# First batch of a gated state-space and expert block: low halves of the shared weights, z and the convolution taps on VectorE

## The chip, the core and the metric

The kernel runs on one core of a Trainium2 chip. The metric is the device time of one execution in microseconds, the median of several runs. TensorE does the matrix products, VectorE, ScalarE and GpSimd the elementwise work, and SyncE (SP) issues most of the transfers. Each engine works through its own list of instructions in order and waits on semaphores for the others.

## What is computed

The input x has 4 batches of 512 rows and 512 columns. Each batch goes through a gated state-space layer driven by a context, and then through a layer of experts; both are added to x with a gate.

```python
# state-space part; hidden = context (512 x 256), z = layernorm(x)
x = einsum('ed,bld->bel', in_proj_w, hidden)
u = silu(conv_4_taps(x, conv_w) + conv_b)
dt_lo, Bm, Cm = split(einsum('ke,bel->bkl', x_proj_w, u))
delta = softplus(einsum('er,brl->bel', dt_proj_w, dt_lo) + dt_proj_b)
state = state * exp(delta * A) + (delta * u) * Bm      # scan over 512 rows, 16 states
y = (sum_n state * Cm + D * u) * silu(z)
x1 = x + tanh(g_xattn) * y
# expert part; h = layernorm(x1)
out = (silu(h @ Ws1) * (h @ Wsg)) @ Ws2                # shared expert
for e in range(7):                                     # routed, weights w_e from a top-3 softmax
    out += (silu(h @ W1[e]) * (h @ Wg[e])) @ W2[e] * w_e
return x1 + tanh(g_ffn) * out
```

## The kernel before

All tiles have 128 partitions; a matrix of 512 x 512 is four tiles of 128 x 512 (T = 4). An expert is a *step*: four up products, four gate products and the down products, 32 steps in all (8 for each of 4 batches). Step 0 of a batch is the shared expert, the others are routed. For precision each product is made of three: every operand is split into a rounded high half and a low half that is the difference, and high x high, high x low and low x high are added. ScalarE makes the high halves of weights (`split_hi`, L1004) and of h (L1019); GpSimd makes the low halves (`split_up`, `h_low`, `split_gate`, `split_down`, L1621 to L1642). In the first batch weights are loaded as they are, split, used and stored split; the later batches load the split halves again. The first shared expert has its own helper, `first_low` on GpSimd (L1613), which runs for the up weights after the scan and for gate and down weights once the normed x1 is there.

The first batch's state-space part runs alone, the parts of the other batches are spread over the expert steps of the batch before. Its order: convolution (ScalarE tap 3, VectorE taps 0 to 2), x-projection, dt, on VectorE the carry of the softplus (`front_carry`, one tile after another), its sum (`front_delta`), delta times u (`front_du`), then for 16 states a multiplication by B (`bmul`, L1284) and a scan (`scan`, L1293), while ScalarE makes the decays and TensorE turns the states to rows and adds them up. z is normed by GpSimd (L1691). After the scan VectorE makes y (L1346), x1 (L1361) and its norm (L1340), TensorE turns it, and `x_low` (L1389) makes the low half of x in columns.

Then `batch(0, 1)` begins with the shared step, in which the front of batch 1 is made as well. On VectorE `step_` calls `between(p)` with the numbers p = 0 to 11 around its four h products (p = 2j before and 2j + 1 behind product j, L1460) and its four accumulations. In the first batch the taps 0 and 1 of batch 1 stand at p = 0, ahead of the first h product, tap 2 at p = 1, the z statistics at p = 3, z at p = 6. On ScalarE `up` does for each j the SiLU of the up product, a weight split, the high half of h, another weight split, and then `after(j)`: for j = 0 the four SiLUs of batch 1's u (`front_silu`) and the router's columns, for j = 1 the router's rows. TensorE waits at the gate product j for `h_made`, which VectorE raises with h product j - 1 (there is one bank for gate products), and after the second gate product for ScalarE's copy of the router's columns. SP loads and stores in one list: next up weights, stores of the split up weights, next gate weights, stores, next down weights, stores, each behind the low halves of the weights that it replaces or stores; `split_hi` waits for the load of the new weights and for the store of the old halves.

Of the kernel before, what the change touches and what calls it, by code (L numbers as in the profile page):

```python
# [17 lines left out]
F32 = mybir.dt.float32  # L18
# [10 lines left out]
def gated_block(nc, t, out):  # L29
# [22 lines left out]
    with ExitStack() as ctx:  # L52
# [183 lines left out]
        def half(w, j, low):  # L236

            part = w_split[w][:, j, low * DI:(low + 1) * DI]
            return part.rearrange("p (k c) -> p k c", k=T) if w < 2 else part
# [587 lines left out]
        def _(act):  # L827
# [208 lines left out]
            def shared_step(b, m=None):  # L1036

                def between(j):
                    if j == 2 and m is not None:
                        scale_u(m)  # L1040
                    if j == 3 and m is not None:
                        front_dt(m, 0)
                        front_init(m, 1)
                        router_exp(b)

                def after(j):
                    if j == 0:
                        if m is not None:
                            front_silu(m)
                        router_columns(b)  # L1050
                    if j == 1:
                        router_rows(b)
                    if m is None:
                        return
                    if j == 2:
                        front_xd(m)
                        front_init(m, 0)
                    if j == 3:
                        front_dt(m, 1)
                        front_ccols(m)  # L1060
                        for et in range(2, T):
                            front_dt(m, et)
                            front_init(m, et)
                        front_ln(m, range(T))
                        table(ACT.Silu)

                up(STEPS * b, between, first_round(STEPS * b), after)
                if first_round(STEPS * b):
                    down(STEPS * b)
# [109 lines left out]
        def _(dve):  # L1179
# [135 lines left out]
            def slot(m, n, r):  # L1315
# [6 lines left out]
                if n < DS:  # L1322
                    (bmul if r % 2 == 0 else scan)(m, n, r // 2)

            def first_mean_and_var(h):

                two = slice(2 * h, 2 * h + 2)
                dve.wait_ge(x2stat, 2 * h + 2)
                dve.memset(pause[:], 0.0)
                for i in (2 * h, 2 * h + 1):  # L1330
                    last = dve.bn_aggr(mv[:, i, :], bn[:, i, :])
                last.then_inc(mv_done, 1)
                dve.wait_ge(mv_done, 2 + h)
                dve.tensor_scalar(var_eps[:, two], mv[:, two, 1], EPS, None, ALU.add).then_inc(first_var, 1)
# [158 lines left out]
            dve.wait_ge(setup_v, 4)  # L1493
            for et in range(T):
                dve.tensor_scalar(diag_D[:, et, :], ident[:], D_col[:, et:et + 1], None, ALU.mult).then_inc(diag_made, 1)
            for et in range(T):
                front_carry(0, (et,))
            front_delta(0)
            front_du(0)
            bmul(0, 0, 0)  # L1500
# [4 lines left out]
            for n in range(1, DS):  # L1505
                if n >= 2:
                    bank, before = mid(0, sum_place(0, n - 2, T - 1))
                    dve.wait_ge(mid_done[bank], before + 1)
                for h in range(2):
                    bmul(0, n, h)  # L1510
                for h in range(2):
                    scan(0, n, h)
            for h in range(2):
                first_make_y(2 * h)
                if h:
                    first_mean_and_var(0)
                residual_add(0, 2 * h)
                first_make_y(2 * h + 1)
                residual_stats(0, 2 * h)
                residual_add(0, 2 * h + 1)  # L1520
                residual_stats(0, 2 * h + 1)
# [3 lines left out]
            def batch(b, m):  # L1525
                if b == 0:
                    x_low(0)

                def shared(p):
                    late = 1 if b == 0 else 0  # L1530
                    if late and p == 0:
                        front_conv(m, range(DC - 2))
                    if p == late:
                        front_conv(m, (DC - 2,))
# [68 lines left out]
        def _(pool):  # L1603
# [6 lines left out]
                pool.wait_ge(first_var, h + 1)  # L1610
                pool.tensor_tensor(rstd[:, two], var_eps[:, two], minus_half[:, two], ALU.pow).then_inc(first_rstd, 1)

            def first_low(w, tiles):  # L1613

                hi, lo = ((w1h, w1l), (wgh, wgl), (w2h, w2l))[w]
                for j in tiles:
                    raw = w_raw[w][:, :, j * P:(j + 1) * P] if w < 2 else w_raw[w][:, j]
                    pool.wait_ge(hi, j + 1)
                    pool.tensor_tensor(half(w, j, 1), raw, half(w, j, 0).bitcast(F32), ALU.subtract).then_inc(lo, 1)

            def split_up(step, j):  # L1621
                pool.wait_ge(w1h, T * step + j + 1)
# [63 lines left out]

            pool.wait_ge(setup_v, 1)
            power(zvar, zrstd, 0)
            pool.wait_ge(zrstd, 1)
            for i in range(T):  # L1690
                pool.tensor_scalar(dA[1][:, i, :], dA[1][:, i, :], mv[:, i, 0:1], rstd[:, i:i + 1],  # L1691
                                   ALU.subtract, ALU.mult).then_inc(zn_ready, 1)
            pool.wait_ge(scan_done, 2 * DS)
            first_low(0, range(T))
            first_power(0)
            first_power(1)
            pool.wait_ge(x2_ready, T)
            first_low(1, range(T))
            first_low(2, range(T))
            batch(0, 1)  # L1700
            for b in range(1, NB - 1):
                batch(b, b + 1)
# [39 lines left out]
```

## Time and profile before

| | us |
|---|---|
| median of three runs | 1356.34 |
| lowest, highest | 1356.17, 1358.11 |
| profiled execution | 1357.95 |
| its span | 1356.2 |
| TensorE matmul busy | 1311.2 (97%) |
| VectorE busy | 969.5 (71%) |
| ScalarE busy | 620.9 (46%) |
| GpSimd busy | 614.6 (45%) |

The span runs from the first instruction to the last; some time lies around it. The chain of the work that ended last gives TensorE 83% and VectorE 12%. Shares over the whole span say little here, as the stages differ: start and front to 46 us, the first batch's scan to about 147, y and norm to 162, the shared step of the first batch to 212, then its routed steps, then the other batches.

### The profile page before, as it was taken

The numbers are of one execution on the slowest core, as the hardware profiler recorded it, in microseconds if no ns is written. First come the engines' busy times: TensorE is split into PE (matmuls) and PEld (weight loads), VectorE is DVE, ScalarE is ACT, GpSimd is POOL, SyncE is SP. The second block draws the span as 40 slices with busy tenths as digits, with TensorE's granted clock in tenths as the row PEclk, the third lists the DMA queues.
The fourth block names the chain that finished last, engine by engine and source line by source line (L and its number), as shares of the span: only waits on it lengthen the run. The fifth ranks groups of instructions, "written<-read, shape, count | busy, mean of one in ns | idle before, by whom it ended". The sixth has DMA issues, their size and how long they took to land.

```text
span 1356.2 us, 17560 instructions
## 1 busy us (share of the span) xinstructions
PE 1311.2 (97%) x5994; PEld 1034.8 (76%) x5994; DVE 969.5 (71%) x1066; ACT 620.9 (46%) x1013; POOL 614.6 (45%) x337
## 2 busy tenths in 40 slices
PE   8799989999999999999999999999999999999999
PEld 4455668777777787888887878888887888888887
DVE  7999867899999776699999666699998623111111
ACT  6788566666565345554454235555443121111111
POOL 2000465788898411467667511666677411111111
PEclk8899989999999999999999999999999999999999
DMA  6211576776667755555556756655554665555562
GB/s 224 78 55 63 210 304 248 275 268 236 221 245 266 290 202 192 195 181 182 175 201 210 279 190 207 200 204 191 174 183 163 217 217 186 186 186 186 186 190 88
DMA packets 92588, 269.69 MB, mean 199 GB/s; under 512 B 11664, under 2 KB 11792, under 8 KB 92128
## 3 DMA queue, kind: packets, MB, share of 16 engines
q1 hardware_dynamic: 87200, 261.54, 56.1%
q10 hardware_dynamic: 5312, 7.16, 1.5%
q8 instruction: 45, 0.74, 0.2%
q14 instruction: 31, 0.25, 0.1%
HBM read 210.73 MB, written 57.93 MB: 198 GB/s over the span
## 4 chain that ended last, share of the span: by engine, by line
PE 83%; DVE 12%; issue 3%; ACT 1%; DMA 0%; POOL 0%; DVEq 0%; ACTq 0%; POOLq 0%
PE ps_hg L528 24%; PE ps_h L528 20%; PE ps_y L528 15%; PE ps_y L709 8%; DVE st L1293 6%; PE ps_mid L607 6%; PE ps_h L597 2%; DVE u L1188 1%; DVE y_rows L1304 1%; PE ps_mid L569 1%; PE ps_y L551 1%; PE ps_hg L597 1%; PE ps_y L597 1%; DVE st L1284 1%; PE ps_y L607 1%
## 5 line engine op out<-in xcount | busy, mean ns | idle before, releaser
L1629 POOL TENSOR_TENSOR h_lo<-h_tmp,h_hi 128x512 fp32r<-128x512 f32 x128 | 236.7, 1853 | 480.9 <-ACT h_hi L1019 418.1
L528 PE MATMUL ps_hg<-x_hi,wg_split 128*128 128x512 f32 x1024 | 345.6, 399 | 4.4 <-DVE h_tmp L1460 4.4
L528 PE MATMUL ps_h<-x_hi,w_split 128*128 128x512 f32 x1024 | 343.2, 397 | 0.5 <-DVE x_lo L1389 0.3
L1293 DVE TENSOR_TENSOR_SCAN st<-dA,st 128x1024 f32<-128x1024 f32 x128 | 327.0, 2564 | 0.0
L1460 DVE TENSOR_TENSOR h_tmp<-h_tmp,ps_hg 128x512 f32<-128x512 f32 x128 | 88.0, 687 | 266.6 <-PE ps_hg L528 262.6
L528 PE MATMUL ps_y<-w_split,h_hi 128*128 128x512 f32 x1024 | 254.0, 395 | 0.0
L1019 ACT ACTIVATE h_hi<-h_tmp 128x512 fp32r<-128x512 f32 x128 | 80.7, 630 | 339.4 <-DVE h_tmp L1460 339.4
L528 PEld LDWEIGHTS ps_hg<-x_hi,wg_split 128*128 128x128 f32 x1024 | 194.1, 190 | 45.1 <-issue 5.1
L528 PEld LDWEIGHTS ps_h<-x_hi,w_split 128*128 128x128 f32 x1024 | 192.2, 188 | 41.4 <-issue 1.8
L528 PEld LDWEIGHTS ps_y<-w_split,h_hi 128*128 128x128 f32 x1024 | 188.5, 188 | 37.9
L1013 ACT ACTIVATE h_tmp<-ps_h 128x512 f32<-128x512 f32 x128 | 76.2, 595 | 280.4 <-PE ps_h L528 279.6
L528 PE MATMUL ps_hg<-x_lo,wg_split 128*128 128x512 f32 x512 | 201.0, 393 | 0.0
L528 PE MATMUL ps_h<-x_lo,w_split 128*128 128x512 f32 x508 | 197.9, 390 | 0.0
L1284 DVE TENSOR_TENSOR st<-u,b_all 128x1024 f32<-128x1024 f32 x128 | 187.7, 1476 | 0.3 <-PE ps_mid L607 0.2
L944 ACT ACTIVATE dA<-delta,neg_A 128x511 f32<-128x511 f32 x256 | 162.8, 708 | 6.3 <-DVE dA L1234 3.5
L607 PEld LDWEIGHTS ps_mid<-ident,st 128*128 128x128 f32 x748 | 90.8, 141 | 59.1 <-issue 24.4
L709 PE MATMUL ps_y<-w_split,h_lo 128*128 128x512 f32 x512 | 134.3, 394 | 0.0
L607 PE MATMUL ps_mid<-ident,st 128*128 128x128 f32 x748 | 112.3, 275 | 21.7 <-DVE st L1293 21.7
L1453 DVE SCALAR_TENSOR_TENSOR acc<-ps_y,coef,acc 128x512 f32<-128x512 f32 x112 | 82.5, 737 | 69.6 <-PE ps_y L709 69.6
L1650 POOL TENSOR_TENSOR st<-st,wg_raw 128x512 f32<-128x512 f32 x48 | 94.5, 1990 | 47.1 <-DVE st L1293 47.1
L528 PEld LDWEIGHTS ps_hg<-x_lo,wg_split 128*128 128x128 f32 x512 | 97.4, 190 | 19.0
L709 PEld LDWEIGHTS ps_y<-w_split,h_lo 128*128 128x128 f32 x512 | 94.6, 188 | 20.8 <-POOL h_lo L1629 1.7
(162 smaller groups left out, 1338.6 us busy)
## 6 DMA issues: line engine op xcount, KB each, us to landing
w_split<-split_scratch SPq DMA_DIRECT2D x192, 512.0 KB, 5.4
wg_split<-split_scratch SPq DMA_DIRECT2D x96, 512.0 KB, 4.6
split_scratch<-w_split SPq DMA_DIRECT2D x64, 512.0 KB, 4.4
b_all<-xd_scratch SPq DMA_DIRECT2D x64, 256.0 KB, 4.1
split_scratch<-wg_split SPq DMA_DIRECT2D x32, 512.0 KB, 3.1
w_raw<-in_W_dram SPq DMA_DIRECT2D x14, 1024.0 KB, 7.8
wg_raw<-in_Wg_dram SPq DMA_DIRECT2D x7, 1024.0 KB, 9.8
dA<-in_x_dram SPq DMA_DIRECT2D x4, 1024.0 KB, 7.2
```

Of the source, the lines that this page charges most:

```text
L528: mm = pe.matmul(out_, lhs[a], rhs[c], start=first and q == 0, stop=last and q == len(sides) - 1)
L607: mm = pe.transpose(ps_mid[bank][:, et * P:(et + 1) * P], st[n % 2][:, et, i * P:(i + 1) * P], ident[:])
L709: mm = pe.matmul(ps_y[i % 3][:], h_lo[:, j, i * P:(i + 1) * P], half(2, j, 0), start=False, stop=j == T - 1)
L944: act.activation(dA[odd][:, et, 1:L], delta[:, et, 1:L], ACT.Exp, scale=neg_A[:, et, n:n + 1]).then_inc(da_ready, 1)
L1013: act.activation(h_tmp[j % 2][:], ps_h1[j % 2][:], ACT.Silu).then_inc(t_done, 1)
L1019: act.activation(h_hi[:, j, :], h_tmp[j % 2][:], ACT.Copy).then_inc(hh_ready, 1)
L1284: dve.tensor_tensor(st[odd][:, two], u[:, two], b_all[odd][:].rearrange("p (a l) -> p a l", a=1).broadcast_to([P, 2, L]), ALU.mult).then_i ...
L1293: dve.tensor_tensor_scan(flat[1], flat[0], flat[1], 0.0, ALU.mult, ALU.add).then_inc(scan_done, 1)
L1453: dve.scalar_tensor_tensor(out=acc[:, i, :], in0=ps_y[i % 3][:], scalar=scale, in1=before[:, i, :], op0=ALU.mult, op1=ALU.add).then_inc(ac ...
L1460: dve.tensor_tensor(h_tmp[j % 2][:], h_tmp[j % 2][:], ps_hg[:], ALU.mult).then_inc(h_made, 1)
L1629: pool.tensor_tensor(h_lo[:, j, :], h_tmp[j % 2][:], h_hi[:, j, :].bitcast(F32), ALU.subtract).then_inc(hl_ready, 1)
L1650: pool.tensor_tensor(st[odd][:, et, :], st[odd][:, et, :], c_all[used % 2], ALU.mult).then_inc(col_scaled, 1)
```

## The change

z of the first batch is normed by VectorE, ahead of the carry, and the carry runs in two pairs of tiles in place of four single ones. The low halves of the shared up weights are made by VectorE between the last scan and the first y, those of the shared down weights by VectorE after `x_low`; GpSimd keeps the gate's. All three of VectorE's convolution taps of batch 1 stand at p = 1, behind the first h product. ScalarE makes the SiLUs of batch 1's u behind the router's rows (j = 1) and no longer ahead of its columns (j = 0).

```diff
                 def after(j):          # ScalarE, shared step
                     if j == 0:
-                        if m is not None:
+                        if m is not None and late(m):
                             front_silu(m)
                         router_columns(b)
                     if j == 1:
                         router_rows(b)
+                        if m is not None and not late(m):
+                            front_silu(m)
...
+            def first_up_low():        # VectorE
+                for j in range(T):
+                    dve.wait_ge(w1h, j + 1)
+                    dve.tensor_tensor(half(0, j, 1), w_raw[0][:, :, j * P:(j + 1) * P], half(0, j, 0).bitcast(F32),
+                                      ALU.subtract).then_inc(w1l, 1)
+            def first_down_low():
+                for j in range(T):
+                    dve.wait_ge(w2h, j + 1)
+                    dve.tensor_tensor(half(2, j, 1), w_raw[2][:, j], half(2, j, 0).bitcast(F32),
+                                      ALU.subtract).then_inc(w2l, 1)
...
-            for et in range(T):
-                front_carry(0, (et,))
+            front_zn(0)
+            front_carry(0, (0, 1))
+            front_carry(0, (2, 3))
             front_delta(0)
...
                     scan(0, n, h)
+            first_up_low()
             for h in range(2):
                 first_make_y(2 * h)
...
                 if b == 0:
                     x_low(0)
+                    first_down_low()
...
                     late = 1 if b == 0 else 0
-                    if late and p == 0:
+                    if late and p == late:
                         front_conv(m, range(DC - 2))
                     if p == late:
                         front_conv(m, (DC - 2,))
...
             pool.wait_ge(setup_v, 1)   # GpSimd
             power(zvar, zrstd, 0)
-            pool.wait_ge(zrstd, 1)
-            for i in range(T):
-                pool.tensor_scalar(dA[1][:, i, :], dA[1][:, i, :], mv[:, i, 0:1], rstd[:, i:i + 1],
-                                   ALU.subtract, ALU.mult).then_inc(zn_ready, 1)
-            pool.wait_ge(scan_done, 2 * DS)
-            first_low(0, range(T))
             first_power(0)
             first_power(1)
             pool.wait_ge(x2_ready, T)
-            first_low(1, range(T))
-            first_low(2, range(T))
+            first_gate_low()
```

`front_zn` is the helper that the other batches use already (L1224); `first_gate_low` is `first_low` for the gate weights alone.

## Rows read from the trace of the kernel before

**Rows 1.** Busy by engine in stretches; columns: stretch, length, busy (count), PEclk, DMA, GB/s.
```profile
46.00:147.00 101.00, 96.87 (x398) 55.41 (x399) 99.63 (x60) 86.28 (x144) 1.06 (x1) 0.97 0.24 80
...
183.00:215.00 32.00, 31.86 (x147) 24.58 (x146) 23.11 (x47) 26.62 (x47) 13.15 (x11) 1.00 0.65 244
```

**Rows 2.** Timeline, z and carry; columns: start, length, engine, line, operation, tiles, count.
```profile
25.30 9.04 POOL L1691 TENSOR_SCALAR dA<-dA,mv,rstd 128x512 f32<-128x512 f32 x4
...
34.21 2.49 DVE L1262 TENSOR_TENSOR delta<-delta,st 128x512 f32<-128x512 f32 x4
...
193.79 1.92 DVE L1224 TENSOR_SCALAR dA<-dA,mv,rstd 128x512 f32<-128x512 f32 x4
...
207.72 0.75 DVE L1247 TENSOR_SCALAR st<-dA 128x512 f32<-128x512 f32 x2
...
210.79 0.74 DVE L1453 SCALAR_TENSOR_TENSOR acc<-ps_y,gate_tanh,z 128x512 f32<-128x512 f32 x1
```

**Rows 3.** Timeline, end of the scan and first y, VectorE and GpSimd.
```profile
141.41 4.45 DVE L1293 TENSOR_TENSOR_SCAN st<-dA,st 128x1024 f32<-128x1024 f32 x2
...
145.94 4.95 POOL L1619 TENSOR_TENSOR w_split<-w_raw,w_split 128x512 fp32r<-128x512 f32 x4 [111.61 <-DVE st L1293]
...
149.09 0.75 DVE L1346 SCALAR_TENSOR_TENSOR y_rows<-ps_h,gate_tanh,z 128x512 f32<-128x512 f32 x1 [3.23 <-PE ps_h L597]
149.94 1.50 DVE L1361 TENSOR_TENSOR z<-y_rows,delta 128x512 f32<-128x512 f32 x1
```

**Rows 4.** Gate halves, taps before step 0, busy beside them, taps next batch.
```profile
160.84 5.94 POOL L1619 TENSOR_TENSOR wg_split<-wg_raw,wg_split 128x512 fp32r<-128x512 f32 x4 [1.11 <-DVE st L1340]
...
163.07 12.70 DVE L1188 SCALAR_TENSOR_TENSOR u<-dA,conv_w,u 128x509 f32<-128x509 f32 x8
...
163.07:175.77 12.70, 9.96 (x44) 7.82 (x42) 12.70 (x10) 3.00 (x5) 12.16 (x8) 0.97 0.57 203
...
489.40 8.01 DVE L1188 SCALAR_TENSOR_TENSOR u<-dA,conv_w,u 128x509 f32<-128x509 f32 x12
```

**Rows 5.** Timeline of TensorE in the shared step of the first batch.
```profile
172.64 0.39 PE L528 MATMUL ps_h<-x_hi,w_split 128*128 128x512 f32 x1
176.52 0.77 PE L528 MATMUL ps_hg<-x_hi,wg_split 128*128 128x512 f32 x1 [3.49 <-DVE h_tmp L1460]
...
182.27 0.66 PE L649 MATMUL ps_mid<-ident,xdbl 128*128 128x128 f32 x4 [0.29 <-ACT xdbl L991]
...
185.31 0.39 PE L528 MATMUL ps_h<-x_hi,w_split 128*128 128x512 f32 x1
...
192.05 0.48 PE L528 MATMUL ps_h<-x_hi,w_split 128*128 128x512 f32 x1
```

**Rows 6.** Timeline of ScalarE and VectorE in the same step.
```profile
177.46 1.13 ACT L865 ACTIVATE u<-u 128x512 f32<-128x512 f32 x2
...
182.72 0.69 DVE L1460 TENSOR_TENSOR h_tmp<-h_tmp,ps_hg 128x512 f32<-128x512 f32 x1 [1.65 <-ACT h_tmp L1013]
...
185.73 0.60 ACT L1013 ACTIVATE h_tmp<-ps_h 128x512 f32<-128x512 f32 x1 [1.03 <-PE ps_h L528]
...
186.75 2.55 ACT L890 ACTIVATE st<-u,D_col 128x512 f32<-128x512 f32 x4
```

**Rows 7.** SP's stores, and transfers' landing (issued 167.2 to 167.6, 176.6 to 177.2).
```profile
167.34 2.83 SPq L394 DMA_DIRECT2D split_scratch<-wg_split  x4
...
split_scratch<-wg_split SPq DMA_DIRECT2D x1, 512.0 KB, 7.0
...
split_scratch<-w_split SPq DMA_DIRECT2D x1, 512.0 KB, 11.0
```

**Rows 8.** A shorter TensorE wait, and the granted clock (PEclk) in two stretches.
```profile
39.96 1.14 PE L584 MATMUL ps_mid<-ident,dA 128*128 128x128 f32 x8 [2.69 <-ACT z L874]
...
40.00:42.00 2.00, 2.00 (x11) 1.39 (x12) 2.00 (x3) 1.47 (x3) 0.00 (x0) 1.00 0.13 49
...
176.50:181.40 4.90, 4.88 (x12) 3.79 (x12) 4.57 (x4) 3.02 (x6) 3.42 (x2) 0.50 1.04 386
```

More of the change, by code:

```diff
@@ L1611, in first_power, with first_gate_low @@
                 pool.tensor_tensor(rstd[:, two], var_eps[:, two], minus_half[:, two], ALU.pow).then_inc(first_rstd, 1)
[L1613 to L1619, printed above, removed]
+            def first_gate_low():
+                for j in range(T):
+                    pool.wait_ge(wgh, j + 1)
+                    pool.tensor_tensor(half(1, j, 1), w_raw[1][:, :, j * P:(j + 1) * P], half(1, j, 0).bitcast(F32),
+                                       ALU.subtract).then_inc(wgl, 1)
             def split_up(step, j):
```

## Prediction

> **What bounds the kernel now.** I read the busy times by stage first, then the waits between the engines, then the order of the instructions from 143 to 216 us, one engine at a time. The stages differ. In the scan of the first batch (46 to 147 us) VectorE is busy for 99.63 of 101 us, TensorE for 96.87 [rows 1]: VectorE paces it, so work taken from VectorE ahead of this loop moves all of the loop. Between the scan and the first expert step VectorE makes y, the residual and the norm one after another, and TensorE only keeps warm. From 162 us TensorE sets the pace: from 183 to 215 us it is busy for 31.86 of 32 us [rows 1]. The one large hole lies between, at 173.03: TensorE has ended the second up product (last matmul 172.64, 0.39 long) and waits 3.49 us for VectorE's first h product [rows 5], because eight convolution taps stand ahead of that product on VectorE and take 12.70 us [rows 4]. After the hole the granted clock is at 0.50, that is 1.2 of 2.4 GHz, for the next 4.9 us [rows 8], so the twelve matmuls of the second gate product take 5.75 us from 176.52 to 182.27 [rows 5], where twelve of the third up product need 2.9 (182.7 to 185.5, about 0.23 each) [rows 5].
>
> The profiled execution took 1357.95 us with a span of 1356.2; the median of the three runs is 1356.34. The sum is made against the profiled execution and taken off the median as it is; the two differ by 1.6 us, less than what this kernel's measurement can tell from no change (about 0.2%, 2.7 us).
>
> **z by VectorE.** GpSimd's four subtract-and-scale instructions, 9.04 us beside VectorE's carry [rows 2], go away. VectorE does them in 1.92 us, the price of the same four for the second batch [rows 2]. Their wait for GpSimd's reciprocal root, with the carry and all else of VectorE queued behind, ends where GpSimd's own four began on it, at 25.30; they end at 27.3; the carry runs in two pairs, each 3.07 us when GpSimd is still (207.72 to 210.79) [rows 2], so to 33.4. The sum after it, which began at 34.21 [rows 2], begins 0.8 earlier by this; for waits on ScalarE that two pairs feel and four single tiles don't I take **0.7**. Bounds: 0 (the carry is not faster without GpSimd beside it and the pairs just pay for z) and 0.8. VectorE paces the loop behind it, so 0.7 arrives at the end of the scan.
>
> **Up weights' low halves.** Four subtractions of two SBUF tiles: 2.49 us, as four of that shape at 34.21 [rows 2]. They go between the last scan (ends 145.86) and the first y (149.09), where VectorE waits 3.23 us for TensorE [rows 3]. That wait covers them with 0.7 to spare; were the cover gone, they would cost 2.5. GpSimd's own four (4.95 us from 145.94) [rows 3] no longer run into the first residual addition, which took 1.50 us [rows 3] where 0.68 is a subtraction of that shape alone (2.49 by four has them 0.62 apart) [rows 2]. The y chain is in order on VectorE, so this gives **0.8** (bounds 0 and 0.9). SP's load of the next up weights and its four stores, which wait for these halves, go out earlier; nothing waits for them. So step 0 begins 1.5 us earlier; all times below are in the clock of before, less 1.5.
>
> **Down weights' low halves and the taps.** GpSimd now makes only the gate's halves ahead of step 0; they start at 160.84 - 1.5 = 159.3 [rows 4]. VectorE ends x_lo at 161.6 (163.07 - 1.5) [rows 4] and makes the four down halves, 2.5 us alone; the rounded halves they wait for were made by ScalarE during the scan. A GpSimd instruction that runs beside such work costs VectorE more: the eight taps needed 12.70 us with GpSimd busy for 12.16 us of them, seven whole instructions and the end of an eighth [rows 4]; twelve taps of the second batch took 8.01 us, 0.67 each [rows 4]. So (12.70 - 8 x 0.67) / 7 = 1.05 us for each GpSimd instruction. With three beside them (two gate halves and the first half of the next up weights) the down halves end at 161.6 + 2.5 + 3.15 = 167.2. The first gate product ends at 168.4 - 1.5 = 166.9: 172.64 + 0.23, less twelve and eight matmuls (up and router) of 0.23, plus the 0.17 until the last one's end [rows 5]. So the halves hold the first h product up by 0.3; it runs 167.2 to 167.9 (0.69) [rows 6], and TensorE wants it at 171.4. The wait at 173.03 is gone.
>
> Now all twelve taps stand behind the first h product and ahead of the second: 8.0 us, plus 1.05 for each of GpSimd's three instructions that are released in that time (low part of h, the gate's and the next up half of the next step; the fourth, the low part of the second h, needs the product behind the taps): 11.2. They end at 179.1, the second h product at 179.8. TensorE has by then done the second gate product at full clock (171.4 to 174.1) and the router's rows and third up product (3.4 us, 182.27 to 185.70) [rows 5] at 177.5, and waits for the second h product until 179.9: **a wait of 2.4 us takes the place of the 3.49**. Behind the taps on VectorE stand that product, the z statistics and the third product; behind the product on ScalarE its rounding, a weight split, the router's rows and the four SiLUs of u, 1.13 us for two [rows 6], which no longer stand before the router's columns.
>
> Does this wait bring the clock down? A wait of 2.69 us at 37.3 us did not: the eight transposes behind it ran in 1.14 us and the granted clock was 1.00 [rows 8]; the one of 3.49 did. I take no fall. Then the third gate product ends at 182.6, where before it ended at 185.5 + 2.75 = 188.3. The x-projection and the transposes of u times D needed 3.8 us from there to the fourth up product at 192.05 [rows 5], so 186.4; but u times D on ScalarE now begins later against the second h product: 186.75 against 182.72 [rows 6], less 1.0 us of waiting for TensorE in between (at 185.73), plus 2.1 for the four SiLUs, so 179.1 + 5.1 + 2.55 = 186.8 at its end [rows 6], and the fourth up product starts at 187.0. **Before 192.05, after 187.0: 5.1 us**, of which 1.5 come from the two edits ahead. From there the order is that of before on every engine.
>
> The Trainium skill (SBUF — State Buffer, Who interferes with whom) says that a VectorE instruction with two SBUF inputs and a GpSimd instruction that reads SBUF exclude each other, and that the one issued second blocks until the first is done. By that rule a GpSimd instruction between two taps costs its whole 1.24 us (4.95 by four) [rows 3] and not the 1.05 of the row: six of them make 1.1 us, and the forecast would be 1352.3.
>
> **ScalarE and the queues.** SP issues the load of the next gate weights once the gate halves are done, and then, from 167.34 [rows 7], the stores of the halves; 1.4 us earlier now. ScalarE's split of those weights must wait for the first of these stores, which landed 7.0 us after its issue [rows 7]; before, ScalarE came to it only behind the first h product, past 176. Now it comes at 168.6 and stands until about 172.9, with the router's columns (two operations, 1.1 us) and the second SiLU behind it. TensorE wants the columns at 174.1 and the SiLU's end is wanted by VectorE at 179.1, so it just fits: nothing, with 3 us at the SiLU in hand and none at the columns. The load of the down weights goes out some 5 us earlier, behind those stores in the same queue.
>
> **Forecast:** 1356.3 - 5.1 = **1351.2 us** (1352.9 for the profiled execution). Its own range, from the bounds of 0 to 1.7 for the two edits ahead and one GpSimd instruction more or less: 1350.2 to 1352.8.
>
> **Rivals.**
> - *The clock falls in the new wait.* 2.4 us lies between no wait and the 3.49 that did it, and the clock fell inside that one, not at its end. Then the third gate product takes 5.4 instead of 2.7, u times D is hidden, and the fourth up product starts at 179.9 + 5.4 + 3.8 = 189.1: 2.9 us gained, **1353.4**. The Trainium skill (TensorE: Matmul & The Clock Gate, Part 1) has the throttled level as the default and activity as what releases it; by that rule every hole is a risk, and the hole of 2.69 speaks against it here.
> - *GpSimd stays out of the way.* Were its three instructions done before or after the taps, these end at 176, TensorE waits for nothing, and the fourth up product starts at 184.0: 8 us gained, **1348.3**. For it: ScalarE holds two of the three back. Against: they are released while the taps still run.
> - *Nothing arrives.* The 5 us could be lost in the batch's later steps, where VectorE and TensorE wait for each other in turn; then **1355.5 to 1356.3**. Against it: no transfer appears in the chain of waits from 195 us on, so what is earlier at 192 has nothing fixed to wait for.
> - *Slower: ScalarE stands at the gate split.* If the store lands later than 7.0 us, the router's columns and with them the third up product are late. At 11.0 us, the latest store of this stretch [rows 7], ScalarE is free of it at 177.5 and TensorE has a hole of 4 us at 174.1, with the clock down: gain about 1.4. Each further us costs one: from 12.4 us it is slower than before, at 16 us **1360**. Against it: the queue is as empty as it was before.
>
> **How the numbers follow.** Forecast 0.45, fallen clock 0.28, GpSimd out of the way 0.10, nothing arrives 0.10, slower 0.07. Left out of the range may be the slower case and the parts of the third and fourth beyond it: 1348.3 to 1354.8. Faster by over 0.2% (below 1353.6) is nearly all of the forecast, the third case and a little over half of the second: 0.43 + 0.10 + 0.15 = 0.68; the slower case by over 0.2% 0.06; the rest, 0.26, within.
>
> **What would show it.** The first scan some 0.7 us earlier; the first residual addition 0.68 and not 1.50; no TensorE wait before the second gate product, one of 2 to 3 us before the third, its twelve matmuls 0.23 apart (forecast) or 0.43 (fallen clock); the taps 11 us long with three GpSimd instructions in them; ScalarE's first gate split starting near 173. A train of taps near 8 or above 14 us, or a hole at the router's rows, would make the prediction wrong.

## Result and profile after

The changed kernel takes **1351.41 us** (median of six runs, 1350.34 to 1354.48) against 1356.38 (1355.55 to 1358.11, six runs): ratio 0.9963, 95% interval 0.9950 to 0.9975, so 5.0 us less (3.4 to 6.8). The forecast was 1351.2, and 1352.9 for the profiled execution. That execution of after is the slowest of its six, 1354.48 us with a span of 1352.7; its page has GpSimd down by 19 us and VectorE up by 2 with twelve more instructions:

```profile
span 1352.7 us, 17559 instructions
PE 1309.0 (97%) x5994; PEld 1032.0 (76%) x5994; DVE 971.6 (72%) x1078; ACT 620.6 (46%) x1013; POOL 595.2 (44%) x325
```

VectorE of after from the first z to the second h product (timeline: start, length, engine, line, operation, out<-in, count, idle time ahead and who ended it). It answers to [rows 2 to 4, 6].

```profile
26.11 0.88 DVE L1510 TENSOR_SCALAR diag_D<-ident,D_col 128x128 f32<-128x128 f32 x4
26.90 1.91 DVE L1226 TENSOR_SCALAR dA<-dA,mv,rstd 128x512 f32<-128x512 f32 x4
...
34.88 1.29 DVE L1264 TENSOR_TENSOR delta<-delta,st 128x512 f32<-128x512 f32 x2
...
147.26 2.47 DVE L1331 TENSOR_TENSOR w_split<-w_raw,w_split 128x512 fp32r<-128x512 f32 x4
150.80 0.75 DVE L1361 SCALAR_TENSOR_TENSOR y_rows<-ps_h,gate_tanh,z 128x512 f32<-128x512 f32 x1 [1.06 <-PE ps_h L597]
152.02 0.69 DVE L1376 TENSOR_TENSOR z<-y_rows,delta 128x512 f32<-128x512 f32 x1 [0.47 <-DVE y_rows L1361]
...
161.95 1.28 DVE L1404 TENSOR_TENSOR x_lo<-ps_mid,x_hi 128x512 fp32r<-128x512 f32 x2
...
164.34 5.98 DVE L1337 TENSOR_TENSOR w_split<-w_raw,w_split 128x512 fp32r<-128x512 f32 x4
170.24 0.68 DVE L1475 TENSOR_TENSOR h_tmp<-h_tmp,ps_hg 128x512 f32<-128x512 f32 x1
170.84 11.12 DVE L1190 SCALAR_TENSOR_TENSOR u<-dA,conv_w,u 128x509 f32<-128x509 f32 x12
181.88 0.68 DVE L1475 TENSOR_TENSOR h_tmp<-h_tmp,ps_hg 128x512 f32<-128x512 f32 x1
```

TensorE, ScalarE and the clock of after in the shared step, which answers to [rows 5 to 8] (timelines of the two engines, then a stretch with its length, busy times, granted clock, DMA share and GB/s):

```profile
177.21 0.66 PE L649 MATMUL ps_mid<-ident,xdbl 128*128 128x128 f32 x4 [0.21 <-ACT xdbl L991]
182.71 0.47 PE L528 MATMUL ps_hg<-x_hi,wg_split 128*128 128x512 f32 x1 [2.07 <-DVE h_tmp L1475]
185.52 3.59 PE L569 MATMUL ps_mid<-u,xproj_w 128*80 128x512 f32 x8
189.53 0.47 PE L528 MATMUL ps_h<-x_hi,w_split 128*128 128x512 f32 x1
193.21 0.48 PE L576 MATMUL ps_mid<-dt_x,dt_w 80*128 80x512 f32 x1 [0.69 <-DVE dt_x L1243]
...
176.05 0.63 ACT L1004 ACTIVATE wg_split<-wg_raw 128x512 fp32r<-128x512 f32 x1 [4.46 <-DMA split_scratch<-wg_split]
186.83 2.56 ACT L890 ACTIVATE st<-u,D_col 128x512 f32<-128x512 f32 x4
190.32 0.59 ACT L905 ACTIVATE dt_x<-ps_mid 80x512 fp32r<-80x512 f32 x1
...
182.70:186.10 3.40, 3.39 (x14) 2.59 (x15) 3.10 (x10) 3.40 (x8) 2.69 (x3) 1.00 1.02 418
```

The wait of 3.49 us is gone, one of 2.07 stands before the third gate product, and the clock stays at 1.00 behind it.

Subtracting the same rows of the two profiled executions gives where the 3.5 us between the two spans come from:

| from | to | before, length | after, length | difference |
|---|---|---|---|---|
| start of the span | diag_D on VectorE | 24.45 | 26.11 | +1.66 |
| diag_D | sum behind the carry | 9.76 | 8.77 | -0.99 |
| that sum | first y (the scan's loop) | 114.88 | 115.92 | +1.04 |
| first y | first `x_low` | 11.58 | 11.15 | -0.43 |
| first `x_low` | fourth up product on TensorE | 31.38 | 27.58 | -3.80 |
| fourth up product | fifth h product (218.32, 216.70) | 26.27 | 27.17 | +0.90 |
| fifth | 89th h product (1017.54, 1016.88) | 799.22 | 800.18 | +0.96 |
| 89th | 91st h product (1032.60, 1029.12) | 15.06 | 12.24 | -2.82 |

The first and third rows are no work of the change. The start hangs on the first weights and the clock: the first matmul on them starts at 6.44 us in before and 6.94 in after, and the matmuls behind it come 0.43 us apart from 8.0 us on in before, from 10.5 on in after (0.85 apart until then). The other profiled executions below, with and without the edits, have diag_D at 23.5 to 24.6 and the loop at 114.4 to 115.7. Start and loop together are thus 2.6 to 3.8 us longer than in these, which accounts for the 3.1 us that this execution lies above its own median.

The sixth row belongs to this execution too: from the fourth up product to the fifth h product all the other kernels' profiles, before's included, have 26.2 to 26.4 us. The last row is the surprise. Late in batch 3, before has a hole that after lacks. VectorE, TensorE and the clock of before (timelines; then a stretch with its length, busy times, granted clock):

```profile
1023.33 0.69 DVE L1460 TENSOR_TENSOR h_tmp<-h_tmp,ps_hg 128x512 f32<-128x512 f32 x1 [1.78 <-PE ps_hg L528]
1023.94 3.43 DVE L1293 TENSOR_TENSOR_SCAN st<-dA,st 128x1024 f32<-128x1024 f32 x1
...
1027.50 0.65 PE L607 MATMUL ps_mid<-ident,st 128*128 128x128 f32 x4 [1.91 <-DVE st L1293]
...
1028.00:1030.00 2.00, 2.00 (x8) 1.56 (x7) 1.53 (x1) 0.00 (x0) 2.00 (x2) 0.59 0.45 180
```

The h product begins 0.35 us later than TensorE allows (it waited 1.78 us where the same product of after waited 1.44), so the scan behind it runs into GpSimd's work: the scan takes 3.43 us and GpSimd's two instructions beside it (`st<-st,wg_raw`) 2.54, where after, in time, has 2.52 for the scan and 4.50 for the two. TensorE waits 1.91 instead of 0.65, and the clock falls. With the taps alone (below) the same hole of 1.91 comes without a fall, and this last row is 13.48 us there: the hole is worth 1.2 us, the fall 1.6 more.

### The profile page after: what moved, and what is told of

The parts are those of the page before. It is cut to its first block, busy times and chain, and to the rows that moved or that the text cites. A ratio compares the mean times of both kernels' runs of the same rounds, so it can differ in the third digit from the quotient of the medians.

```text
span 1352.7 us, 17559 instructions
## 1 busy us (share of the span) xinstructions
PE 1309.0 (97%) x5994; PEld 1032.0 (76%) x5994; DVE 971.6 (72%) x1078; ACT 620.6 (46%) x1013; POOL 595.2 (44%) x325
## 4 chain that ended last, share of the span: by engine, by line
PE 81%; DVE 13%; issue 3%; ACT 2%; DMA 0%; POOL 0%; DVEq 0%; ACTq 0%; POOLq 0%
PE ps_hg L528 24%; PE ps_h L528 20%; PE ps_y L528 15%; PE ps_y L709 8%; DVE st L1295 7%; PE ps_mid L607 5%; PE ps_h L597 2%; DVE y_rows L1306 1%; DVE st L1286 1%; PE ps_hg L597 1%; PE ps_y L597 1%; PE ps_y L551 1%; PE ps_mid L569 1%; ACT dA L944 1%; DVE u L1190 1%
```

## The experiments

The theory on record: the moved work gains 5.1 us up to the fourth up product, GpSimd's instructions cost the taps 1.05 each, the wait of 2 us leaves the clock up, and nothing behind it changes. Rivals: z and the up halves bring nothing to the total; the clock falls; the gain is GpSimd's. Medians, and ratios to before with their 95% intervals:

| run | median us | ratio |
|---|---|---|
| e_taps_only | 1356.11 | 0.9995 (0.9986 to 1.0004) |
| e_z_only | 1354.05 | 0.9978 (0.9969 to 0.9987) |
| e_up_only | 1354.41 | 0.9980 (0.9971 to 0.9989) |
| e_z_back | 1351.48 | 0.9958 (0.9942 to 0.9975) |
| e_silu_back | 1354.45 | 0.9981 (0.9972 to 0.9991) |
| e_down_back | 1352.91 | 0.9971 (0.9959 to 0.9984) |
| e_longer_wait | 1351.89 | 0.9963 (0.9949 to 0.9977) |
| e_pool_hold | 1347.51 | 0.9932 (0.9918 to 0.9945) |
| e_before_pad2 | 1355.06 | 0.9986 (0.9977 to 0.9995) |
| e_before_pad12 | 1355.61 | 0.9991 (0.9982 to 1.0000) |
| e_after_pad8 | 1349.90 | 0.9953 (0.9939 to 0.9967) |
| e_hold_pad8 | 1346.31 | 0.9925 (0.9911 to 0.9938) |

**One part alone, on the kernel before.** The taps with the SiLUs; z with the paired carry; the up halves.

```diff
-                    if late and p == 0:
+                    if late and p == late:
# and ScalarE's front_silu(m) from j == 0 to j == 1
```

> Before, with only the taps behind the first h product and the SiLUs of u behind the router's rows; GpSimd keeps all low halves and z. Theory (the move pays only if GpSimd is out of the way): the wait before the second gate product goes, but GpSimd's down halves and its next instructions, about five, run beside the taps, which take some 13 us; TensorE waits about 4 us before the third gate product, the clock falls there, and the time is that of before within 1.5 us. Rival (the move alone carries the gain): taps about 11 us, a wait near 2 us at full clock, about 4 us faster than before.

```diff
-            for et in range(T):
-                front_carry(0, (et,))
+            front_zn(0)
+            front_carry(0, (0, 1))
+            front_carry(0, (2, 3))
# and GpSimd's four tensor_scalar away
```

> Before, with only z by VectorE and the carry in pairs. Theory of the prediction (VectorE paces the scan, so work taken from it ahead arrives): from the first carry instruction to delta's sum about 8.0 us in place of 8.96, and the last scan earlier by the same 0.7 to 1.0 against the start. Rival (TensorE takes it back in the loop): the sum 1 us earlier, the last scan earlier by less than 0.4, with more waiting of VectorE for TensorE inside the loop. Time: 0 to 1 us faster, within what can be told from no change.

```diff
                     scan(0, n, h)
+            first_up_low()
# and GpSimd's wait for the scan and first_low(0, range(T)) away
```

> Before, with only the up weights' low halves on VectorE after the last scan. Theory of the prediction: the four take 2.5 us inside VectorE's wait, the first residual addition 0.68 in place of 1.50, the norm of x1 0.8 us earlier against the last scan. Rival (another wait stands behind GpSimd): the first residual addition waits for something else, the rows of x above all, and the norm comes 0.3 to 0.5 us earlier. Then up to 0.8 us faster, within what can be told from no change.

With the taps alone the wait only moves: GpSimd still makes the down halves beside the taps, the taps take 13.52 us, and the hole before the third gate product is 4.43 long. The time is that of before, as the theory had it. VectorE, then TensorE:

```profile
169.03 13.52 DVE L1190 SCALAR_TENSOR_TENSOR u<-dA,conv_w,u 128x509 f32<-128x509 f32 x12
...
183.30 0.54 PE L528 MATMUL ps_hg<-x_hi,wg_split 128*128 128x512 f32 x1 [4.43 <-DVE h_tmp L1462]
187.71 2.74 PE L569 MATMUL ps_mid<-u,xproj_w 128*80 128x512 f32 x6
```

So the taps need the down halves' move. z alone brings 3.0 us and the up halves 2.7 by their ratios, more than was written, but not where they were put. Each is worth what was said where it stands (z 0.97: 8.78 from diag_D to the sum, 9.75 in the taps' run; the up halves 0.80: 10.78 from first y to `x_low`, 11.58 in before), and by the fifth h product no more of it is left than the start varies. Both profiles then lack the hole at 1027: TensorE waits 0.66 and 0.65 there, and 1.91 still in that of the taps.

**One part undone, on the changed kernel.** z on GpSimd again; the SiLUs ahead of the router's columns again; the down halves on GpSimd again.

```diff
-            front_zn(0)
-            front_carry(0, (0, 1))
-            front_carry(0, (2, 3))
+            for et in range(T):
+                front_carry(0, (et,))
# and GpSimd's four tensor_scalar back
```

> The changed kernel, with z back on GpSimd and the carry in single tiles. Theory of the prediction: 0.7 us slower than the changed kernel. Rival (nothing of z arrives): the same, and the last scan as far behind the first carry as in the changed kernel within 0.3 us.

```diff
                     if j == 0:
-                        if m is not None and late(m):
+                        if m is not None:
                             front_silu(m)
...
-                        if m is not None and not late(m):
-                            front_silu(m)
```

> The changed kernel, with the four SiLUs of u back ahead of the router's columns on ScalarE. Theory (the SiLUs must move with the taps, as ScalarE in order would hold the router's columns until the taps are done): TensorE waits some 5 us before the router's rows, the clock falls, and the time is about that of before or 1 us above, 1356 to 1358. Rival (the order on ScalarE doesn't matter): the time of the changed kernel within 1 us.

```diff
-                    first_down_low()
...
             first_gate_low()
+            # GpSimd: the same four subtractions of first_down_low
```

> The changed kernel, with the down weights' low halves back on GpSimd behind the gate's. Theory (they must leave GpSimd, or they stand beside the taps): the first h product comes at the end of the gate product, but two or more of the four run beside the taps and the next up half and the low part of h wait behind them; taps 13 us, a wait of 3 us or more before the third gate product, clock falls there, 2 to 4 us slower than the changed kernel. Rival (the place of the down halves is worth nothing): within 1 us of the changed kernel.

Without the SiLUs' move ScalarE waits for the taps ahead of the router's columns, and TensorE has a hole of 5.08 us with its clock down behind it (four transposes in 1.11 us, 0.66 at full clock). The kernel is 3.0 us slower than the change, less than was written, since the wait before the third gate product goes: the taps, with two GpSimd instructions beside them, take 10.05 us. Without the down halves' move the taps take 13.50 us as in the first run, and the hole is 4.41. From the first `x_low` to the fifth h product that costs 3.5 us (58.27, and 54.75 in after), but the median is only 1.5 above the change, below the 2 to 4 that were written, and the intervals of the two ratios overlap: 0.95 come back between the fifth and the 89th h product, where this list lacks the late products told of below. ScalarE and TensorE of the first, TensorE of the second:

```profile
175.13 2.61 ACT L865 ACTIVATE u<-u 128x512 f32<-128x512 f32 x4 [2.45 <-DVE u L1188]
...
178.28 1.11 PE L649 MATMUL ps_mid<-ident,xdbl 128*128 128x128 f32 x4 [5.08 <-ACT xdbl L991]
```

```profile
181.11 0.77 PE L528 MATMUL ps_hg<-x_hi,wg_split 128*128 128x512 f32 x1 [4.41 <-DVE h_tmp L1475]
186.37 3.85 PE L569 MATMUL ps_mid<-u,xproj_w 128*80 128x512 f32 x8
```

z back on GpSimd gives the time of the changed kernel (1351.48), as the rival had it; but its profile is not that of the change with 0.97 added. The clock falls behind a wait of 2.29 us (twelve gate matmuls and what follows take 4.29 from 179.96, where the change needs 2.81), and the late h products told of below are absent. Equal totals don't show that z is worth nothing. TensorE, then stretches:

```profile
179.96 0.47 PE L528 MATMUL ps_hg<-x_hi,wg_split 128*128 128x512 f32 x1 [2.29 <-DVE h_tmp L1475]
184.25 3.72 PE L569 MATMUL ps_mid<-u,xproj_w 128*80 128x512 f32 x8
...
180.00:182.00 2.00, 2.00 (x7) 1.63 (x8) 2.00 (x4) 2.00 (x5) 1.45 (x2) 0.77 1.04 424
182.00:184.00 2.00, 2.00 (x6) 1.52 (x6) 1.03 (x7) 2.00 (x5) 1.90 (x2) 0.50 1.03 420
```

**The suspected costs, on the changed kernel.** Two z statistics (1.27 us) ahead of the second h product make the wait longer; a wait holds GpSimd until the twelve taps are done.

```diff
+                    if b == 0 and p == late + 1:
+                        front_z_stats(m, (0, 1))
                     if p == late + 2:
-                        front_z_stats(m, range(T))
+                        front_z_stats(m, (2, 3) if b == 0 else range(T))
```

> The changed kernel, with two of the four z statistics ahead of the second h product (1.2 us more on VectorE there). The wait before the third gate product grows from 2.1 to about 3.3 us. Theory (a hole of this length brings the clock down, one of 2.1 doesn't): the twelve matmuls of the third gate product take about 5 us in place of 2.7, and the fourth up product starts some 3 us later than in the changed kernel. Rival (the clock holds here too): they take 2.7, and it starts 1.2 us later.

```diff
             def step_(step, ...):          # GpSimd
                 for j in range(T):
                     ahead(j)
+                    if isinstance(step, int) and step == 0 and j == 0:
+                        pool.wait_ge(conv_done, 2 * T * (DC - 1))
```

> The changed kernel, with GpSimd held ahead of its first instruction of step 0's loop until all twelve taps are done (one more wait). Theory (each GpSimd instruction beside the taps costs VectorE about 1 us): the taps take 8.0 us in place of 11.1, the second h product comes 3 us earlier, the wait of 2.1 us before the third gate product is gone, and the time is 2 to 3 us below that of the changed kernel, about 1349. Rival (the taps' length is not GpSimd's doing, or what is gained is lost at the next wait, for the low part of dt): taps 11 us, or the same time as the changed kernel within 1 us.

The wait grew to 3.20 us, and the clock fell, not in it but 1.2 us behind it: five gate matmuls at full clock, the rest at half, 4.14 us to the x-projection. From the first `x_low` the fourth up product comes 2.6 us later than in after (30.15, 27.58) and the fifth h product 1.6 later; the time, 1351.89, can't be told from that of the change. TensorE, then a stretch:

```profile
180.81 0.47 PE L528 MATMUL ps_hg<-x_hi,wg_split 128*128 128x512 f32 x1 [3.20 <-DVE h_tmp L1475]
...
182.82 0.63 PE L528 MATMUL ps_hg<-x_lo,wg_split 128*128 128x512 f32 x1
...
182.00:184.00 2.00, 2.00 (x6) 1.57 (x6) 0.68 (x5) 2.00 (x5) 2.00 (x3) 0.53 1.02 416
```

Holding GpSimd back is the largest single step of all: the taps take the 8.01 us of [rows 4], TensorE has no wait for an h product in the whole step, the x-projection begins at 179.57, and the kernel takes 1347.51 us, 3.9 below the change where 2 to 3 were written. From the first `x_low` to the fifth h product it is 3.4 us shorter than after (51.33, 54.75). The low part of h that GpSimd makes late is wanted late enough. VectorE, GpSimd, TensorE:

```profile
166.74 8.01 DVE L1190 SCALAR_TENSOR_TENSOR u<-dA,conv_w,u 128x509 f32<-128x509 f32 x12
...
174.84 1.30 POOL L1641 TENSOR_TENSOR w_split<-w_raw,w_split 128x512 fp32r<-128x512 f32 x1 [10.42 <-DVE u L1190]
...
179.57 3.59 PE L569 MATMUL ps_mid<-u,xproj_w 128*80 128x512 f32 x8
```

**What makes a product late far from the change?** Several kernels have h products that begin late, and not the same ones. Counting VectorE's instructions in the trace, waits included, puts the late ones at numbers 320 and 1344 in before and with the taps alone, 320 and 448 with z or the up halves alone, 832, 960 and 1216 in after and in the runs with GpSimd held, the longer wait and the SiLUs back: always 64 more than a multiple of 128, with the product's wait directly ahead. (The text on record below calls these numbers multiples of 128; they are odd multiples of 64. And of the three products that it names in after, the one at 729.70 is the 59th of the kernel, not the 66th.) Tiny writes, in a wait of VectorE's and to a tile that nothing reads, shift the numbers and nothing else.

```diff
+        idle = sb("idle", [P, n])            # n = 2, 12 or 8
...
+            for i in range(n):
+                dve.memset(idle[:, i:i + 1], 0.0)
             for h in range(2):
                 first_make_y(2 * h)
```

> The kernel before with two tiny VectorE writes (one column each, to a tile that nothing reads) between the last scan and the first y, where VectorE waits 3 us for TensorE: they shift the numbers of all later VectorE instructions by two and change nothing else. Theory (place in the instruction list): in the trace of before the h product at 1023.33 begins 0.35 us late although TensorE had its gate product ready, and it is VectorE's 1344th instruction with its waits counted, a multiple of 128; in after the products at 623.61, 729.70 and 904.68 begin 0.35 late, the 832nd, 960th and 1216th. Shifted by two, no h product directly behind its wait stands at such a place, so the hole of 1.91 us on TensorE at 1027.5 with its fallen clock doesn't come: 1353.7 to 1354.2 us, ratio 0.998. Rival (the late hole belongs to the time, a transfer or a neighbour at that moment): the hole stays, 1356.2 to 1356.8, ratio 1.000.

> The same with twelve tiny writes, which gives the later VectorE instructions of before the numbers that they have in after. Theory: no late hole (2.8 us gained), but the three products that are late in after (48th, 66th and 77th of the kernel) begin 0.35 us late here too: 1354.5 to 1355.0 us, ratio 0.9987. Rival: twelve writes that are hidden in a wait change nothing: 1356.2 to 1356.8, the product at 1023 late and no other.

> The changed kernel with eight tiny writes on VectorE behind the low halves of the up weights, in its wait of 1.06 us for TensorE. Theory: none of the three late products (0.33 us each) and no wait of 0.47 us ahead of the first residual addition, so 1350.1 to 1350.6 us, ratio to before 0.9955. Rival (the three belong to transfers, or what they cost is made up later): 1351.3 to 1351.8 as the changed kernel.

> The same eight writes in the changed kernel with GpSimd held until the taps are done (1347.5). Theory: 1346.1 to 1346.7 us, ratio 0.9923, the fastest of all versions. Rival: 1347.3 to 1347.9.

Two writes that do nothing (0.07 us in a wait of 3.4) take the hole out of the kernel before: the product that began at 1023.33 begins at 1022.95, the scan takes 2.53, TensorE waits 0.66, and from the 89th to the 91st product 2.8 us are gone. The kernel takes 1355.06 us where the kernel before beside it took 1357.29: by the ratio 0.14% less, 0.7 to 3.1 us, which is less than was written and takes in the 2.8 of the rows. With twelve, which give before the numbers of after, the hole goes too, and instead the products that are late in after are late here, to the same numbers: 832, 960, 1216. The median, 1355.61, is higher than was written; its profile loses 1.3 us more in the shared step, where the clock fell at another moment. VectorE and TensorE of the one, of the other, and VectorE of after ("issue": it waited for nothing that the profile shows):

```profile
1022.95 0.69 DVE L1461 TENSOR_TENSOR h_tmp<-h_tmp,ps_hg 128x512 f32<-128x512 f32 x1 [1.43 <-PE ps_hg L529]
1023.55 2.53 DVE L1294 TENSOR_TENSOR_SCAN st<-dA,st 128x1024 f32<-128x1024 f32 x1
...
1026.21 0.65 PE L608 MATMUL ps_mid<-ident,st 128*128 128x128 f32 x4 [0.66 <-DVE st L1294]
```

```profile
626.09 0.69 DVE L1461 TENSOR_TENSOR h_tmp<-h_tmp,ps_hg 128x512 f32<-128x512 f32 x1 [0.31 <-issue]
906.93 0.69 DVE L1461 TENSOR_TENSOR h_tmp<-h_tmp,ps_hg 128x512 f32<-128x512 f32 x1 [0.36 <-issue]
...
1027.84 0.65 PE L608 MATMUL ps_mid<-ident,st 128*128 128x128 f32 x4 [0.65 <-DVE st L1294]
```

```profile
623.61 0.69 DVE L1475 TENSOR_TENSOR h_tmp<-h_tmp,ps_hg 128x512 f32<-128x512 f32 x1 [0.28 <-issue]
904.68 0.69 DVE L1475 TENSOR_TENSOR h_tmp<-h_tmp,ps_hg 128x512 f32<-128x512 f32 x1 [0.37 <-issue]
```

Eight writes in the changed kernel take the late products out, and the wait of 0.47 us ahead of the first residual addition with them (that addition is number 192 in after): 1349.90 us, 1.5 less than the change, though the intervals of the two ratios overlap. The rows have 0.37 from first y to `x_low` and 1.01 between the fifth and the 89th h product; in the shared step this profile loses some 0.5 against after, as the clock falls behind its wait of 2.04 us. With GpSimd held as well it is **1346.31 us, the fastest of all**, 0.75% below before (0.62 to 0.89); its runs lie at 1346.05 to 1346.88, those without the writes at 1347.45 to 1347.94. VectorE of after with eight writes:

```profile
147.10 0.75 DVE L1362 SCALAR_TENSOR_TENSOR y_rows<-ps_h,gate_tanh,z 128x512 f32<-128x512 f32 x1 [0.70 <-PE ps_h L598]
147.95 0.69 DVE L1377 TENSOR_TENSOR z<-y_rows,delta 128x512 f32<-128x512 f32 x1
...
619.63 0.69 DVE L1476 TENSOR_TENSOR h_tmp<-h_tmp,ps_hg 128x512 f32<-128x512 f32 x1
```

## Why the prediction came out, and which step of it failed

**The total was met, but in part by luck: the sum lacks two terms of opposite sign.** The steps, against the rows above:

| step | predicted | measured |
|---|---|---|
| z by VectorE and the pairs | 0.7 (0 to 0.8) | 0.99 |
| up halves | 0.8 (0 to 0.9) | 0.43; 0.80 where the addition isn't number 192 (10.78 from first y to `x_low` with eight writes) |
| down halves beside GpSimd | 5.65 | 5.98 |
| the taps | 11.2 | 11.12 |
| TensorE's new wait, clock behind it | 2.4, full | 2.07, full |
| first `x_low` to ScalarE's gate split | 13.7 (172.9 less 160.67 - 1.5) | 14.1 |
| first `x_low` to the fourth up product | 3.6 less | 3.80 less |
| price of a fallen clock (the rival's 5.1 - 2.9) | 2.2 | 1.4 at the fourth up product, 0.45 by the fifth h product (runs with eight writes and with z back) |
| behind the fourth up product | nothing | 0.90 lost |
| far behind it | nothing | 0.96 lost, 2.82 gained |

- *"VectorE paces the scan", and z's gain "arrives at the end of the scan".* Up to the loop z gave more than was said, with its cost of 1.91 and the pairs at 3.08 each. That it arrives is not to be seen in this one execution, whose loop is 1.04 us longer; the loops of the profiled executions vary by 1.5 us with no tie to the edits. It stays argued.
- *The down halves, the taps, GpSimd's price.* The down halves held the first h product until 170.24 and cost nothing, as TensorE wants it at the second gate product, which began at 174.12 without a wait. Twelve taps took 8.01 us with no GpSimd instruction beside them, 10.05 with two, 11.12 with three: 1.02 and 1.04 for each, where 1.05 was read from eight taps and seven instructions. The Trainium skill (SBUF — State Buffer, Who interferes with whom) would have each cost its whole length; GpSimd's own is 1.30 alone in the run with GpSimd held, and 3 x 1.30 makes 11.9, an estimate. The measurement lies 0.8 below it: such an instruction delays the taps by less than it lasts.
- *"I take no fall."* In after's profile the clock held, as said, but the margin was thin: behind the same wait it fell at 2.29 us with z back on GpSimd, and at 2.04 us, shorter than after's 2.07, with eight writes. The rival of the fallen clock was worth its 0.28; its price was too high, as the table shows.
- *ScalarE.* It stood at its gate split for the store, 4.46 us, and TensorE waited 0.21 us for the router's columns. The slower rival's hole needed a store 4 us later.
- *"From there the order is that of before on every engine."* **This is the step that failed.** The order of the instructions is the same, their distance is not. The four SiLUs and u times D now end on ScalarE at 189.39, with a rounding and a weight split still ahead of the copy, so the x-projection's result is copied at 190.32, 1.2 us after it is there. The sum dt_x on VectorE (1.58 us beside GpSimd, 0.68 in before) ends at 193.06, and TensorE waits 0.69 us for it. By the fifth h product 0.90 of the gain is lost. Where the clock fell (2.04, 2.29 and 3.20 us) and where GpSimd was held, this stretch takes 26.2 to 26.4 us as in before: there ScalarE's work is done by the time the x-projection ends. So a full clock ahead of the x-projection buys less than its matmuls save.
- *Twelve more VectorE instructions.* The prediction costed what they do, not that they renumber all behind them. Before pays 2.8 us for one product that falls on such a number and sets off a hole; after pays 0.36 at the 48th product, of which 0.29 stay, and 0.32 behind the 77th, while the delay of the 59th is made good by the next product. (0.33 more are lost ahead of the 66th, on TensorE: the matmul at 786.56 starts 0.49 us after the one before it ended, in before 0.16, and the profile shows nothing that it waited for. Its cause is open.) So of the median's 5.0 us some 1.2 (0 to 2.4, by the run with twelve writes) would have come from the numbers alone, and some 3.8 are the work of the change, for which the rows have 0.99 + 0.43 + 3.80 - 0.90 = 4.3.

*Nothing arrives* was wrong: of the 3.80 us gained at the fourth up product 0.90 are lost by the fifth h product and 0.96 more by the 89th, and the rest stays. *GpSimd out of the way* was wrong for this kernel, whose three instructions do run beside the taps, and right as a price: holding them back gives 3.9 us more (1347.51) where the rival had 2.9 (1348.3 against 1351.2).

## To carry to other kernels

Cost the work, then compare two profiles stage by stage even where the total agrees with the forecast: here a stall 850 us behind the edit made up for a loss right behind it. Before believing a gain of 2 us, pad the engine's list with a few empty instructions in an idle stretch and see whether before gains it too. Where two engines disturb each other, a wait that keeps one of them still during the other's critical stretch can be worth more than moving work between them.

## What the runs showed of the hardware

**Places in VectorE's list.** An h product that stands 64 behind a multiple of 128, directly behind its wait, began some 0.35 us late in the profiles of nine kernels, and in time when the list was shifted. So did other work at such a place: the residual addition at 192 in after, and a small write at 320 in before with two writes (0.43 us after its wait's end). Where such a place falls on work that isn't behind a wait, no delay was seen (number 320 of after is one of the router's small operations, 0.12 us from its neighbours), nor where VectorE was still busy when the wait ended (number 1216 with the up halves alone, a scan behind an h product). What the engine does there isn't shown; that the place decides it is, by the two shifts of before.

**The clock.** Holes of 2.07 us (after) and 2.69 [rows 8] left the granted clock at 1.00; holes of 2.04 (after with eight writes), 2.29, 3.20 and 3.49 were followed by 0.50 to 0.53. The hole of 1.91 near 1027 us was followed by 0.59 in before and by 1.00 with the taps alone. So their length alone doesn't decide in this range. Nor does the fall come at a fixed place: behind the same hole of 3.5 us the first gate matmul took 0.77 us in before and 0.47 with z alone, where the twelve ran at full clock and the fall came in a second wait. The Trainium skill (TensorE: Matmul & The Clock Gate, Part 1) says of the clock's rise that its point varies from run to run of one kernel. These rows, of falls and of one profile for each kernel, fit that and don't show it. In the shared step a hole of some 2 us is a bet, with about 1.5 us at stake up to the x-projection (4.29 against 2.81), of which some 0.45 are left at the fifth h product. After with eight writes, the taps alone, z alone:

```profile
178.62 0.47 PE L529 MATMUL ps_hg<-x_hi,wg_split 128*128 128x512 f32 x1 [2.04 <-DVE h_tmp L1476]
...
180.00:182.00 2.00, 2.00 (x6) 1.59 (x5) 1.69 (x8) 2.00 (x5) 1.90 (x3) 0.50 1.03 422
```

```profile
1026.90 0.65 PE L607 MATMUL ps_mid<-ident,st 128*128 128x128 f32 x4 [1.91 <-DVE st L1295]
...
1028.00:1030.00 2.00, 2.00 (x11) 1.63 (x10) 0.93 (x1) 0.00 (x0) 2.00 (x1) 1.00 0.18 70
```

```profile
174.81 0.47 PE L528 MATMUL ps_hg<-x_hi,wg_split 128*128 128x512 f32 x1 [3.53 <-DVE h_tmp L1460]
...
180.56 1.12 PE L649 MATMUL ps_mid<-ident,xdbl 128*128 128x128 f32 x4 [2.74 <-ACT xdbl L991]
```
